# First scale rows by broadcast products, stacked q/k rows awaited by group, pass reordered, in a transformer block kernel

### What is the reference?

```python
mod = jax.nn.swish(c) @ w_mod + b_mod
sh_msa, sc_msa, g_msa, sh_mlp, sc_mlp, g_mlp = jnp.split(mod, 6, axis=1)
xn = _ln(x) * (1 + sc_msa[:, None, :]) + sh_msa[:, None, :]
qkv = (xn @ w_qkv + b_qkv).reshape(B, N, 3, NH, HD).transpose(2, 0, 3, 1, 4)
q, k, v = (qkv[0], qkv[1], qkv[2])
q = _ln(q, g_q)
k = _ln(k, g_k)
attn = jax.nn.softmax(jnp.einsum('bhqd,bhkd->bhqk', q, k) * HD ** (-0.5), axis=-1)
o = jnp.einsum('bhqk,bhkd->bhqd', attn, v)
o = o.transpose(0, 2, 1, 3).reshape(B, N, H) @ w_proj + b_proj
x = x + g_msa[:, None, :] * o
xn2 = _ln(x) * (1 + sc_mlp[:, None, :]) + sh_mlp[:, None, :]
h = jax.nn.gelu(xn2 @ w1 + b1, approximate=True)
x = x + g_mlp[:, None, :] * (h @ w2 + b2)
```

### What was edited?

- The scale rows of sequence 1, too, come from broadcast products. One store of all seven kinds of rows takes the place of two, and comes after the b2 row is made.
- The columns of `w_qkv` are permuted so that units 0 to 2 read stack group 0, units 3 to 5 group 1, and 6 and 7 group 2. The DMAs go group by group, with a semaphore for each, and a unit waits for its own group alone. Bytes and number of DMAs stay.
- `raw_tail` lies where `hidden`, `hid_hi` and `hid_lo` will be, `raw_mod` where `prob`, `attn` and others will be. Main and tail weights have semaphores of their own; the low rows of the tail no longer include the last one.
- The head is reordered on all engines: q/k chains of sequences 0 and 1 and the w_proj split go earlier, the w1 rounding and split go into pass 0, w2 is loaded after the first stack. ScalarE fills `qkT` in place of GpSimd.
- In a pass VectorE does the layer norm of p+3 before the low parts of p+1; it was after them. `down(m, 3)` moves to the next pass, `down(m, 1)` ahead of `ln_transpose(0, p + 3)`, `values(p, 3)` behind the q/k transposes. `gelu(m, 2)` goes ahead of `ln_high(0, p + 3)`, and `ln_scale(1, p)` and the hidden split that follows it ahead of `ln_low(0, p + 3)`.

```diff
-        def stack_rows(engine, s_done, r, q_part, k_part):
-            for h in range(BLOCK_HEADS):
-                at = HALF * (h % 2) + HD * r
+        def stack_rows(engine, s_done, k, r, q_part, k_part):
+            for j in range(2):
+                h, at = 2 * k + j, HALF * j + HD * r
                 src = qk_parts[HD * h:HD * (h + 1), q_part:k_part + 1:k_part - q_part, :, :]
-                engine.dma_start(qkT[at:at + HD, h // 2, :, :, :].bitcast(F32).rearrange("p c b n -> p c (b n)"),
+                engine.dma_start(qkT[at:at + HD, k, :, :, :].bitcast(F32).rearrange("p c b n -> p c (b n)"),
                                  src.bitcast(F32).rearrange("p a b n -> p a (b n)")).then_inc(s_done, 16)
+
+        def scored_before(n, k):
+            return UNITS * (n - 1) + min(BLOCKS * (k + 1), UNITS) if n else 0
...
-                sp.wait_ge(s_score, UNITS * n)
-                stack_rows(sp, s_stk, 2, Q_HI, K_LO)
-                stack_rows(sp, s_stk, 1, Q_LO, K_HI)
+                for k in range(BLOCKS):
+                    sp.wait_ge(s_score, scored_before(n, k))
+                    stack_rows(sp, s_stk[k], k, 2, Q_HI, K_LO)
+                    stack_rows(sp, s_stk[k], k, 1, Q_LO, K_HI)
...
+            load_x(1)
             sp.dma_start(g_both[:, :, :].rearrange("p i d -> p (i d)"), gains.broadcast_to((P, 2 * HD))).then_inc(s_g, 16)
             sp.dma_start(g_cols[:, :], gain_cols).then_inc(s_g, 16)
-            load_x(1)
             load_mod(slice(2 * H, NMOD), s_mod2)
             sp.dma_start(b2_rows[:, :], b2.broadcast_to((SEQS, H))).then_inc(s_b2, 16)
             load_weights("proj")
+            load_x(2)
             load_weights("w1")
-            sp.dma_start(raw_w2[:, :, :], w2.rearrange("(k p) n -> p k n", p=P)).then_inc(s_w2raw, 16)
-
-            sp.wait_ge(s_rows, 2)
-            sp.dma_start(mod_scratch[:, 0:2, :], mod_rows[:, 0:2, :]).then_inc(s_stored, 16)
+            sp.wait_ge(s_rows, 6)
+            sp.wait_ge(s_gb2, 1)
+            sp.dma_start(mod_scratch[:, :, :], mod_rows[:, :, :]).then_inc(s_stored, 16)
             sp.wait_ge(s_stored, 16)
-            load_scale(0, 1)
-            load_x(2)
-            sp.wait_ge(s_rows, 4)
-            sp.wait_ge(s_gb2, 1)
-            sp.dma_start(mod_scratch[:, 2:ROWS, :], mod_rows[:, 2:ROWS, :]).then_inc(s_stored, 16)
-            sp.wait_ge(s_stored, 32)
             load_scale(0, 2)
             load_x(3)
             stack(0)
+            sp.dma_start(raw_w2[:, :, :], w2.rearrange("(k p) n -> p k n", p=P)).then_inc(s_w2raw, 16)
             load_scale(0, 3)
             load_x(4)
...
             def scores(p, u):
+                if u % BLOCKS == 0 and u:
+                    pe.wait_ge(s_stk[u // BLOCKS], STACKED_LOW * (p + 1))
+                    pe.wait_ge(s_stkh[u // BLOCKS], STACKED_HIGH * (p + 1))
...
-            for kind in range(2):
-                last = mod_product(psum[:, 4 + kind, 0:H], lambda k, rows: silu[0:rows, k, 0:1].broadcast_to((rows, P)), kind)
-            last.then_inc(s_bcmm, 1)
+            for n in range(2):
+                for kind in range(2):
+                    last = mod_product(psum[:, 4 + 2 * n + kind, 0:H],
+                                       lambda k, rows: silu[0:rows, k, n:n + 1].broadcast_to((rows, P)), kind)
+                last.then_inc(s_bcmm, 1)
             for kind in range(2):
                 last = mod_rows_product(kind, kind)
             last.then_inc(s_rowmm, 1)
             pe.wait_ge(s_ident, 1)
             ln_transpose(0, 0)
+            pe.wait_ge(s_w["qkv"], 1)
+            pe.wait_ge(s_scale[0], 32)
+            for half in range(2):
+                qkv(0, 0, half)
+            pe.wait_ge(s_rows, 2)
+            for half in range(2):
+                qkv(0, 1, half)
+            ln_transpose(0, 1)
             pe.wait_ge(s_mod2, 32)
-            pe.wait_ge(s_rows, 2)
             for kind in range(2, 4):
                 last = mod_rows_product(kind, 2 + kind)
             last.then_inc(s_rowmm, 1)
-            pe.wait_ge(s_w["qkv"], 1)
-            for t in range(TILES):
-                for half in range(2):
-                    qkv(0, t, half)
-            pe.wait_ge(s_rows, 3)
+            pe.wait_ge(s_v, 1)
+            for half in range(2):
+                qkv(1, 0, half)
+            pe.wait_ge(s_rows, 4)
             for kind in range(4, 6):
                 last = mod_rows_product(kind, kind)
             last.then_inc(s_rowmm, 1)
-            ln_transpose(0, 1)
-            pe.wait_ge(s_v, 1)
-            for t in range(TILES):
-                if t == 1:
-                    pe.wait_ge(s_v, 2)
-                for half in range(2):
-                    qkv(1, t, half)
-            pe.wait_ge(s_xs[0], 2)
-            for i in range(BLOCKS):
-                if i == 2:
-                    pe.wait_ge(s_qkl, 1)
-                qk_transpose(0, i)
-            pe.wait_ge(s_qkl, 3)
+            qk_transpose(0, 0)
+            qk_transpose(0, 1)
+            pe.wait_ge(s_rows, 6)
+            qk_transpose(0, 2)
+            pe.wait_ge(s_v, 2)
+            for half in range(2):
+                qkv(1, 1, half)
+            pe.wait_ge(s_v, 4)
             ln_transpose(0, 2)
...
-                pe.wait_ge(s_stk, STACKED * (p + 1))
-                pe.wait_ge(s_stkh, STACKED_HIGH * (p + 1))
+                pe.wait_ge(s_stk[0], STACKED_LOW * (p + 1))
+                pe.wait_ge(s_stkh[0], STACKED_HIGH * (p + 1))
                 if p == 0:
-                    pe.wait_ge(s_qkz, 2)
-                    pe.wait_ge(s_xs[0], 3)
-                    pe.wait_ge(s_rows, 4)
-                    pe.wait_ge(s_v, 4)
+                    pe.wait_ge(s_qkl, BLOCKS)
...
+                    down(p - 2, MU - 2)
                     down(p - 2, MU - 1)
                 scores(p, 2)
                 values(p, 0)
                 if older:
                     pe.wait_ge(s_yg, TILES * (p - 1))
+                elif p == 0:
+                    pe.wait_ge(s_xs[0], 3)
                 scores(p, 3)
+                scores(p, 4)
                 if ahead:
                     qkv(p + 2, 0, 0)
-                scores(p, 4)
+                scores(p, 5)
                 if ahead:
                     qkv(p + 2, 0, 1)
                 values(p, 1)
-                scores(p, 5)
                 scores(p, 6)
                 scores(p, 7)
-                values(p, 2)
                 if ahead:
                     pe.wait_ge(s_v, TILES * (p + 2) + 1)
                     qkv(p + 2, 1, 0)
-                values(p, 3)
+                values(p, 2)
                 if ahead:
                     qkv(p + 2, 1, 1)
                 if more:
                     pe.wait_ge(s_exp, UNITS * p + UNITS - 1)
                     qk_transpose(p + 1, 0)
                     qk_transpose(p + 1, 1)
+                values(p, 3)
...
+            for c, fill in enumerate((table_in, one_col)):
+                nc.scalar.activation(qkT[:, :, c, :, :], fill[:, 0:1].rearrange("p (a b n) -> p a b n", a=1, b=1)
+                                     .broadcast_to((P, BLOCKS, BLOCKS, SEQ)), ACT.Copy)
+            first_scale(0)
             act.wait_ge(s_rowmm, 1)
-            nc.scalar.activation(mod_rows[:, 0, :], psum[0:SEQS, 0, 0:H], ACT.Copy).then_inc(s_rows, 1)
-            nc.scalar.activation(mod_rows[:, 1, :], psum[0:SEQS, 1, 0:H], ACT.Identity, bias=one_col[0:SEQS, 0:1]).then_inc(s_rows, 1)
-            act.wait_ge(s_tail0, 1)
+            for kind in range(2):
+                mod_row(kind, kind)
+            first_scale(1)
             act.wait_ge(s_centred, 1)
             round_weights("qkv")
             ln_high(0, 0)
-            act.wait_ge(s_rowmm, 2)
-            nc.scalar.activation(mod_rows[:, 2:4, :], psum[0:SEQS, 4:6, 0:H], ACT.Copy).then_inc(s_rows, 1)
+            round_tail("qkv")
             round_weights("proj")
+            round_tail("proj")
             qkv_read(0, 0)
             qkv_read(0, 1)
+            ln_high(0, 1)
+            act.wait_ge(s_rowmm, 2)
+            for kind in range(2, 4):
+                mod_row(kind, 2 + kind)
+            qkv_read(1, 0)
             act.wait_ge(s_rowmm, 3)
-            nc.scalar.activation(mod_rows[:, 4, :], psum[0:SEQS, 4, 0:H], ACT.Identity, bias=one_col[0:SEQS, 0:1])
-            nc.scalar.activation(mod_rows[:, 5, :], psum[0:SEQS, 5, 0:H], ACT.Copy).then_inc(s_rows, 1)
-            ln_high(0, 1)
-            qkv_read(1, 0)
-            qkv_read(1, 1)
+            for kind in range(4, 6):
+                mod_row(kind, kind)
             for i in range(BLOCKS):
                 qk_high(0, i)
-            round_weights("w1")
+            qkv_read(1, 1)
             ln_high(0, 2)
             load_table(ACT.Exp)
-            act.wait_ge(s_stored, 32)
+            act.wait_ge(s_stored, 16)
...
-                for u in range(5):
+                for u in range(6):
                     exp(p, u)
                 if ahead:
```

(119 more changed lines are left out.)

63 lines of the change are left out of this document (35 added, 28 removed).

### Where does the old version spend its time?

The page is one execution under the profiler, slowest core; times in us unless marked ns, Lnnn a source line. Parts: engine busy times, 40 slices in busy tenths (PEclk is TensorE's granted clock), DMA queues, the critical chain, the costliest instruction groups (busy, mean ns, idle before and its releaser), DMA issues.

```text
span 393.1 us, 6446 instructions
## 1 busy us (share of the span) xinstructions
PE 311.1 (79%) x2392; PEld 252.7 (64%) x2392; DVE 231.6 (59%) x553; ACT 201.5 (51%) x344; POOL 43.0 (11%) x80
## 2 busy tenths in 40 slices
PE   1886631595529999999889998998999889979995
PEld 0444521364415689678858885887689668838995
DVE  6654348424961387658754776588547667525632
ACT  1245161356115565755674577457654756664431
POOL 7000030003000030003000300130012003000000
PEclk9969675589556999999999999999999999999999
DMA  7992125601351045304520451045105514610010
GB/s 203 228 303 63 39 57 141 199 1 31 124 150 52 2 108 161 103 33 137 145 90 30 133 164 46 31 136 160 47 12 142 153 37 104 190 48 2 1 47 30
DMA packets 22363, 38.13 MB, mean 97 GB/s; under 512 B 4056, under 2 KB 14786, under 8 KB 22328
## 3 DMA queue, kind: packets, MB, share of 16 engines
q1 hardware_dynamic: 20024, 32.36, 28.5%
q0 software_dynamic: 2304, 5.31, 5.2%
HBM read 19.31 MB, written 2.42 MB: 55 GB/s over the span
## 4 chain that ended last, share of the span: by engine, by line
PE 45%; ACT 14%; issue 12%; SPq 10%; DVE 10%; DMA 8%; DVEq 0%; ACTq 0%
PE psum L379 20%; SPq L207 9%; PE psum L481 9%; PE psum L434 7%; ACT prob L687 6%; DMA mod_scratch<-mod_rows 3%; PE psum L422 3%; DMA qkT<-qk_parts 3%; PE psum L411 2%; ACT L635 2%; PE psum L445 2%; DVE hid_lo L925 2%; DMA raw_mod<-in_b_mod 2%; DVE z_qkv L816 1%; PE psum L365 1%
## 5 line engine op out<-in xcount | busy, mean ns | idle before, releaser
L687 ACT ACTIVATE prob<-psum 128x1024 f32<-128x1024 f32 x64 | 62.0, 1023 | 33.3 <-PE psum L422 23.8
L422 PE MATMUL psum<-qkT 55*128 55x256 f32 x256 | 29.7, 337 | 28.0 <-DMA qkT<-qk_parts 18.8
L481 PE MATMUL psum<-w_hi,hid_hi 128*128 128x288 f32 x144 | 44.8, 311 | 4.9 <-DVE hid_lo L925 4.9
L422 PEld LDWEIGHTS psum<-qkT 55*128 55x128 f32 x256 | 19.8, 203 | 43.2 <-issue 30.0
L885 DVE COPY attn<-psum 128x256 f32<-128x256 f32 x32 | 13.6, 424 | 54.7 <-PE psum L434 54.7
L481 PE MATMUL psum<-w_hi,hid_lo 128*128 128x288 f32 x144 | 42.5, 295 | 0.0
L481 PE MATMUL psum<-w_lo,hid_hi 128*128 128x288 f32 x144 | 42.3, 294 | 0.0
L434 PE MATMUL psum<-prob,v_ext 128*32 128x256 f32 x512 | 36.0, 401 | 5.0 <-ACT prob L687 4.8
L703 ACT ACTIVATE hidden<-psum 128x512 f32<-128x512 f32 (+1 forms) x40 | 21.8, 546 | 30.5 <-PE psum L379 30.5
L925 DVE TENSOR_TENSOR hid_lo<-hidden,hid_hi 128x512 fp32r<-128x512 f32 (+1 forms) x40 | 25.4, 636 | 20.2 <-ACT hid_hi L703 19.4
L207 POOL DMA_DIRECT2D qkT<-qk_parts x48 | 24.2, 512 | 114.6 <-ACT qk_parts L681 114.6
(11 more groups left out here) (137 smaller groups left out, 653.7 us busy)
## 6 DMA issues: line engine op xcount, KB each, us to landing
qkT<-qk_parts SPq DMA_DIRECT2D x96, 108.0 KB
qkT<-qk_parts POOLq DMA_DIRECT2D x48, 108.0 KB, 2.8
x_ln<-in_x SPq DMA_DIRECT2D x8, 288.0 KB, 4.1
gate<-mod_scratch SPq DMA_DIRECT2D x16, 144.0 KB, 3.7
x_res<-in_x SPq DMA_DIRECT2D x8, 288.0 KB, 4.3
scale_rows_mlp<-mod_scratch SPq DMA_DIRECT2D x8, 288.0 KB, 4.6
out<-y SPq DMA_DIRECT2D x8, 288.0 KB, 2.2
scale_rows_qkv<-mod_scratch SPq DMA_DIRECT2D x7, 288.0 KB, 3.8
```

The lines of the kernel that those rows point to most:

```text
L422: last = nc.tensor.matmul(psum[:, two + j, kt * SEQ:(kt + 1) * SEQ], qkT[rows, u % BLOCKS, 1, u // BLOCKS, kt * P:(kt + 1) * P], qkT[rows, ...
L481: last = nc.tensor.matmul(psum[:, t, 0:H], a[:, i % 2, tok], w[:, f, :], start=(f == 0 and n == 0), stop=(f == FT - 1 and n == 2))
L687: nc.scalar.activation(prob[:, u % 4, :].rearrange("p (c n) -> p c n", c=2), psum[:, score_bank(u):score_bank(u) + 2, :], ACT.Exp).then_in ...
```

### How fast was the old version?

| | before |
|---|---|
| median of 3 runs | 396.07 us (393.73 to 398.13) |
| profiled execution, its own time | 394.93 us |
| its span | 393.1 us |
| busy: TensorE, VectorE, ScalarE, GpSimd | 311.1, 231.6, 201.5, 43.0 us |
| mean granted TensorE clock | 0.911 |
| first scores of pass 0, of pass 1 | 72.20, 117.05 us |

### What was predicted before the run?

The prediction took the head before the first scores (72.2 us) and pass 0's serial middle as bounds, with later passes limited by TensorE. It summed 11 + 7 + 5 = 23 us off 396.07 to 373 us, range 361 to 384.

### What happened to the run time?

New time over old: 0.9236, so faster.

| | before | changed |
|---|---|---|
| median | 396.38 us (393.73 to 398.13, 4 runs) | 366.03 us (365.15 to 366.36, 4 runs) |
| ratio, 95% interval | 1 | 0.9236 (0.9181 to 0.9291) |
| profiled execution, its own time | 394.93 us | 365.15 us |
| its span | 393.1 us | 363.4 us |
| busy: TensorE, VectorE, ScalarE, GpSimd | 311.1, 231.6, 201.5, 43.0 us | 307.6, 227.8, 206.3, 40.1 us |

What follows compares the result with a forecast made beforehand.

Steps and rivals of the forecast that it cites:

- Head: forecast 11 us: Before the first scores: an earlier stack issue and fewer awaited issues start the scores at about 61 us, 11 us won.
- the stack would be issued about 2 us sooner: Head: by the rows, the first stack is issued at about 54 us against 56.02, only 2 us won.
- the scores would start after the first group's landing: Head: four issues awaited, not twelve, and a landing of 3 us; before, scores came 16.2 us after the first issue.
- the broadcast products remove a wait of 16.5 us: Head: broadcast products make the second sequence's scale rows, which waited 13.14 us for a store and 3.41 for a load.
- by half of 8.14: Head: price of six more products, put at 3.9 us, which with the row reads precede the rounding of the weights.
- Pass 0: forecast 7 us: Serial middle of pass 0: 8 us and 6 us won, against 3.5 and 4 us of w1 work, net 7 us.
- the norm moved ahead of the low parts: Pass 0: a scale load held the stack until VectorE's late layer norm; doing that norm first gives 8 us back.
- the eight issues that leave the wait: Pass 0: eight of the stack's twelve issues are no longer awaited before the second pass's scores, 6 us more won.
- the w1 rounding and split in pass 0: Pass 0: roundings ahead of the next high parts cost 3.5 us, the split ahead of the fourth norm's low part 4.
- Passes 1 to 7: forecast 5 us: Later passes: remaining stack waits and part of those behind the projection go, 5 us in all; TensorE stays the limit.
- The way to slower: Row products and w1 work eat both gains, each TensorE-bound pass loses 1 us: about 402 us; slower by over 1%: 0.03.
- The clock: Clock strip at 5 tenths before and in pass 0: a denser head may raise it or not; no size given.

### Why was the prediction right in its sum, and where its terms were off?

**The main cause.** Each group of score units waits for its own stacked rows. With that one wait undone, TensorE waiting for all three groups before each pass, the kernel took 391.0 us against 366.0; with the old order inside the passes on top of it 394.8 us, the time of before (ratio 0.9998, 0.995 to 1.0045). With the groups kept and only the pass order put back it took 377.8 us. So the gain is the group wait (17.0 us alone) and the new pass order (3.8 us alone), and another 8.0 us that they give only together (394.8 - 366.0 - 17.0 - 3.8). Worked out from the ratios, which compare each kernel with the one before in its own set, the three are 16, 3.5 and 10.5 us. The order's part alone is not quite clear of noise (ratios 0.991 and 0.9998, whose intervals overlap a little); the group wait's is clear of it. The rest of the change, the head's products and reordering among it, is worth 0 within 2 us by itself: its first scores come 4.0 us sooner (68.24 against 72.20), but its passes 1 to 7 take 1.8 us longer.

The forecast of 373 us had 23 us off; 30 were measured, within the stated range of 361 to 384 us. Its terms were 11, 7 and 5 us for the head, pass 0 and the later passes, against 9.84, 9.62 and 10.24.

**Head: forecast 11 us, measured 9.84.** This step was right in its main term. The prediction said the stack would be issued about 2 us sooner and the scores would start after the first group's landing and not after all twelve issues. Issued: 55.29 us against 56.02, so 0.7 and not 2. Scores after the first issue: 7.1 us against 16.2, so 9.1 (0.7 and 9.1 make the 9.8), where the forecast had 9. With all groups awaited the head took 68.79 us, 6.4 more; most of the remaining 3.4 us are the issues themselves, 10.2 us for twelve against 13.13, which the prediction did not have. The prediction's reading that the broadcast products remove a wait of 16.5 us (13.14 store, 3.41 load) but pay with longer products was right in kind, and a run weighed it: with the store and load put back the weights were rounded from 19.26 us and not from 22.51 (the prediction's price was 3.9 us, "by half of 8.14", which is 4.07), the first scores came 2.1 us sooner, and the kernel took 364.4 us. The load was issued at 28.27 us, with w2 no longer loaded ahead of it, against 30.87 before; and the chain that ended last does not pass through it any more, as the norm was ready (33.49 us) when TensorE had done the products of sequence 0 (33.70). That is the work of the reordering.

**Pass 0: forecast 7 us, measured 9.62.** The net was near by luck, its terms were not. The prediction gave 8 us to the norm moved ahead of the low parts, since the stack had waited 8.7 us for it, and another 6 us to the eight issues that leave the wait. But in the kernel before TensorE stood only 6.03 us for the stack ahead of pass 1:

```profile
117.05 1.22 PE L422 MATMUL psum<-qkT 55*128 55x256 f32 x8 [6.03 <-DMA qkT<-qk_parts]
```

Both terms bid for that one wait, and 14 us can't be had from it. Either part of the change alone took about 6.6 us off pass 0 (from 44.21 us with old order and all groups awaited to 37.60 with groups alone and 37.69 with the order alone), both together 9.0 (35.23). In the changed kernel the wait is gone and the limit is another: pass 1 starts when VectorE has made the MLP's norm, for which TensorE stands 5.83 us. With that norm alone put behind the low parts again the stack was issued at 91.15 us, 6.3 us later, and pass 0 lost 1.7 us, the whole kernel 2.3. What a DMA's issue wins is won only if its landing ends a wait, and with the group wait it did not. The prediction charged 7.5 us for the w1 rounding and split in pass 0. Moved into the head, where ScalarE and VectorE stand idle, they gave back 1.2 us of pass 0, as the projection products stand beside the split, and 2.0 us of the profiled execution (medians 363.3 against 366.0, ratios 0.922 against 0.9236: not clear of noise). So terms of 14 and 7.5 us, both too large and with opposite signs, made the 7. Besides the 6.03 us, the wait for the last rows of the attention output ahead of the projection fell from 3.7 to 1.9 us, and TensorE's busy time from 27.05 to 25.50 us at a granted clock of 0.79 against 0.69.

**Passes 1 to 7: forecast 5 us, measured 10.24.** This is the term of the sum that was mis-sized most, by half. The prediction took these passes to be limited by TensorE, by strip digits of 8 and 9, and credited only the waits for stacks and part of those behind the projection. But TensorE stood 27.2 of 276.05 us there. The waits of the kernel before in that stretch (waited for: us in total, times, longest; `prob` are the exponentials, `hid_lo` the low part of the MLP's hidden layer, `xs_tail_mlp` and `o_tail` the last rows of the MLP's input and of the attention output, `attn` the attention read):

```profile
PE psum L422 <- DMA qkT<-qk_parts: 8.7, 5, 6.0
PE psum L422 <- ACT prob L687: 7.5, 10, 0.9
PE psum L481 <- DVE hid_lo L925: 4.9, 12, 0.6
PE psum L434 <- ACT prob L687: 4.8, 10, 0.9
...
PE psum L445 <- DVE attn L885: 0.5, 1, 0.5
```

and of the changed one:

```profile
PE psum L427 <- DVE xs_tail_mlp L870: 5.1, 7, 1.2
PE psum L450 <- DVE attn L920: 3.8, 7, 0.5
PE psum L381 <- DVE o_tail L936: 2.5, 7, 0.4
PE psum L427 <- ACT prob L699: 1.8, 2, 0.9
PE psum L439 <- ACT prob L699: 1.2, 2, 0.6
PE psum L486 <- DVE hid_lo L960: 0.3, 1, 0.3
```

Two families of waits went, and each part of the change removes one. The order removes those for the exponentials and for the hidden low parts: 17.2 us before, 3.3 after, and 18.7 again with the old order put back. In their place it has 8.9 us of short waits for the norm's tail and the last attention read (0.5 us before). The group wait removes those for the stack: 8.7 us before, none after. The new order without it raises them to 18.5 us. In one pass of that kernel the stack was issued 3.2 us sooner in the pass than before (22.1 against 25.2 us after its first scores), but its twelve issues took 13.38 us and not 9.94, so they ended no sooner (35.5 against 35.2 us), while the products of the pass were done sooner and TensorE stood. (The passes compared start at 146.24 us there and at 157.82 us in the kernel before.) With all groups awaited this stretch took 279.12 us, longer than the 276.05 of before. With groups alone it took 276.24 us, as short waits for the exponentials took their place. Only both together give 265.81 us. The listed waits fell by 14 us in all and TensorE's standing by 8.2, so such a list sizes a family of waits only roughly.

**The way to slower** that the prediction named, 1 us lost in each TensorE-bound pass by the new order, did not come in the changed kernel (36.34 to 36.42 us in passes 2 to 4, 35.70 in pass 5). Where the order stood without the groups, it came in one pass of four (passes 2 to 5: 38.55, 39.71, 37.71 and 38.11 us, against 38.40, 38.02, 37.59 and 38.02 before). The clock was left open in the forecast: its mean rose from 0.78 to 0.87 in the head and from 0.69 to 0.79 in pass 0, and what that gave is within the measured terms above, not apart from them.

What stays open: no run took the overlap of SyncE's and GpSimd's issues away by itself, so its price is read from traces alone. And a stack issued ahead of the store of the rows, which would use the 6.8 us by which the low parts of the head come sooner, was not tried.

### What carries over to other kernels?

When many DMAs feed one consumer, order them as it consumes, and let each part of the consumer wait for its own; this was worth 17 to 25 us here with the same bytes and the same number of DMAs. A reordering that saves short waits can only show once the transfer behind it is off the path, so try such pairs together before judging either. Before adding up what two changes take off a wait, look how long it is: two terms of 8 and 6 us stood here against a wait of 6.03. A busy strip of 8 and 9 tenths over seven passes still hid 27 us of standing: sum the waits of the stretch before calling it bound.

### What did the runs show of the hardware that was not expected?

Twelve issues of equal DMAs on SyncE took from 9.9 to 14.5 us (the changed kernel's from 267.88 to 282.37): most took 0.79 us, single ones up to 2.9. How long they took went with what GpSimd did. In the kernel before and in the changed one:

```profile
178.56 3.01 POOL L207 DMA_DIRECT2D qkT<-qk_parts  x6 [6.58 <-ACT qk_parts L681]
...
183.04 9.94 SPq L207 DMA_DIRECT2D qkT<-qk_parts  x12
```

```profile
158.13 2.99 POOL L212 DMA_DIRECT2D qkT<-qk_parts  x6 [7.62 <-ACT qk_parts L693]
...
158.72 13.03 SPq L212 DMA_DIRECT2D qkT<-qk_parts  x12
```

Where GpSimd had ended its six issues of the stack before SyncE began, the twelve took 9.9 to 10.8 us; where SyncE began while GpSimd was at it, 0.6 to 0.9 us after its start, they took 11.7 to 14.5. This holds for all 64 stacks of the eight traces. The new order, which issues the stack as soon as its parts are there, brought the two together in every pass from pass 0 on, and lengthened the issuing by 2 to 3 us; the old order did so only in its last three. The first stack of the head went the other way: 13.13 us beside GpSimd's issues before, 10.23 us behind them in the changed kernel. Why the one lengthens the other was not tested.

The Trainium skill, "DMA: Bandwidth & Descriptors", "Issuing engines are not separate DMA queues", says that initiating DMAs on several engines saves only the sequencer's time, "which is usually small relative to the DMA itself". This trace differs in the second half: one issue of 0.79 us on SyncE against 3.7 us from issue to landing for GpSimd's in the median is a fifth, and with twelve in a row the issues, not the landing, set when the last rows arrived.

The two kernels with the new head in which a pass waits for all of its stack spread over 8.9 and 8.4 us (387.15 to 396.01 and 392.14 to 400.54 us, 10 runs each), those with a wait for each group over 0.7 to 4.3 us, in only four runs each. That a wait on late DMAs also makes a time uneven is an observation of these runs; its cause was not tested.
